# A language-model tower: constants ahead of the gathers, weights turned one stage earlier, score buffers cleared one at a time

## The chip, the cores and the metric

The kernel runs on 1 core of a Trainium2 chip. The time is that of one execution on the device, in microseconds (us). Five engines work beside each other: TensorE (PE; PEld is its weight load), VectorE (DVE), ScalarE (ACT), GpSimd (POOL) and SyncE (SP), which here only issues transfers. Each runs its own queue in order and waits on semaphores.

## The reference

2048 tokens (4 batches of 512, width 256) pass an embedding and two layers. The change lies in the first two steps:

```python
# embedding: four tables of widths 256, 64, 16, 4; each token is in one of them
for i in range(4):
    mask = (flat >= left) & (flat < right)
    e = einsum('td,pd->tp', tables[i][idx], projs[i])
    out = out + where(mask[:, None], e, 0.0)
h = out * 256 ** 0.5
# stick-breaking attention, 16 heads of 16
x = layernorm(h);  q, k, v = x @ Wq.T, x @ Wk.T, x @ Wv.T
logits = einsum('bhid,bhjd->bhij', q, k) * 16 ** -0.5
att = exp(log_z + re_cum_log_beta)      # from log_sigmoid and a reversed cumulative sum
h = h + ((att @ v) + (1 - att.sum(-1)) * v) @ Wo.T
```

Then come a mixture of 8 experts (top 2), an attention layer with 8 heads, and two layers of local attention with a gated feed-forward.

## The kernel before

The tokens lie in 16 tiles of 128 (`NT`), four to a batch (`T` = 4, `B` = 4). The program is a row of blocks, one per stage; all engines meet at the end of each.

**Embedding** (`consts_and_embedding`). VectorE makes a row number for each token, and which table it is in (`index`, up to 13). GpSimd gathers each tile's rows of a joined table with one indirect DMA (L201), sixteen in all, and then makes the constants: six memsets (L204 to L209: `ident_bf`, `scan_floor`, `window_mask`, `half`, `one_row`, a column of `xT`) and four selects (L211 to L219), which count up `made` to 10. After that it computes the normalization's `pow` (L153) of batches 0 to 2. ScalarE waits for all ten constants (`made`), then copies the identity into `ident` (L259), and TensorE waits for that. Per tile VectorE multiplies the gathered row by the table masks (`feat`, four operations, L246), TensorE transposes it with `ident` (L296), ScalarE copies it (L269, L271), TensorE projects it (L287) and ScalarE scales it into `h` (L263). In the queue of VectorE the statistics (L134, L137, L139) and the normalization (L146, into `ca_all`, called `xn_all`) of batches 0 to 2 stand behind the `feat` of tiles 7, 11 and 15. SP issues the loads of the ids, of `proj_w` and of six tensors of the next stage (L195; 256, 256, 512, 512, 256 and 5 KB) one behind the other.

**Attention** (`stick_breaking`). Its large tiles lie in `big`, one after the other; what no longer fits there gets a buffer of its own. GpSimd first waits for the six weights and turns the query and key weights in eight copies into `wqk` (L481), takes the `pow` of batch 3, clears the two buffers `u` and writes their ones (L486, L490), makes constants of the routing (L491 to L499), and then computes `dxT` (`slope`, L505) for the batch. Twelve pieces of a batch (`x0`, `x1`, `q0`, `q1`, `k0`, `k1`, `u0`, `v0` to `v2`, `u1`, `v3`) are made by TensorE and written by ScalarE; for batch 0 all twelve come first, and those of later batches are spread over the steps of the batch before. TensorE waits for `weights_turned`, ScalarE for the four clearings (`u_cleared`) ahead of its table load and first piece:

```python
act.wait_ge(u_cleared, 4)
act.wait_ge(loaded_sb, 16 * 6)
act.preload_act_table(ACT.Sigmoid)
for k in range(NP):
    piece(0, k)
```

Then 64 steps of four heads each run: logits (L795), sigmoid (L711), scan on VectorE (L635), transposes (L810), copies (L722), weighted sums (L826). Beside them SP fills `xs` and `ys` in DRAM (`moe_in`, `moe_out` in the profile) with zeros; GpSimd waits for that only when it scatters, in the last batch. The rest of the program is not touched.

Of the kernel before, what the change touches and what calls it, by code (L numbers as in the profile page):

```python
# [13 lines left out]
P = 128  # L14
# [30 lines left out]
def program(nc, ids, emb, proj, sb_wq, sb_wk, sb_wv, sb_wv2, sb_wo2, kinds, router, w13, w2, ca_wq, ca_wk, ca_wv, ca_wo,  # L45
            w_gates, rms_w, trig, wqkv, qk_scale, ffn_wo, ln_g, ln_b, w1, b1, w2f, b2, xs, ys, out):
    with ExitStack() as ctx:
# [30 lines left out]
        big = sb("big", [P, MOE_E * (C * 2 * MOE_F + MOE_F // P * D)])  # L78

        def sem(name):  # L80
# [6 lines left out]
                    for view, w in zip(sb_views(sb_w), [sb_wq, sb_wk, sb_wv2, sb_wo2, sb_wv])] + [(row_kind[:, :], kinds)]  # L87
# [3 lines left out]
                             window_mask, half, one_row, xT, xn_all, sb_norm, sb_loads, loaded_sb)  # L91
# [5 lines left out]
        stick_breaking(nc, bank, h, pause, half, sb_norm, ident, scan_floor, xn_all, xn, xT, sb_w, big, row_kind,  # L97
# [59 lines left out]
def consts_and_embedding(nc, sb, bank, ids, emb, proj, proj_w, h, ident, ident_bf, scan_floor,  # L157
                         window_mask, half, one_row, xT, xn_all, norm, weights, loaded_sb):


    with ExitStack() as ctx:
# [18 lines left out]
        made = sem("made")  # L180
# [8 lines left out]
        with nc.Block() as block:  # L189
            @block.sync  # L190
            def _(sp):
                sp.dma_start(ids_sb[:, :], ids).then_inc(ids_in, 16)
                sp.dma_start(proj_w[:, :, :], proj.rearrange("c p n -> p c n")).then_inc(proj_in, 16)
                for dst, src in weights:
                    sp.dma_start(dst, src).then_inc(loaded_sb, 16)  # L195

            @block.gpsimd
            def _(pool):
                pool.wait_ge(index, 12)
                for t in range(NT):  # L200
# [3 lines left out]
                pool.memset(ident_bf[:], 0.0).then_inc(made, 1)  # L204
                pool.memset(scan_floor[:], 0.0).then_inc(made, 1)
                pool.memset(window_mask[:], 0.0).then_inc(made, 1)
                pool.memset(half[:], -0.5).then_inc(made, 1)
                pool.memset(one_row[:], 1.0).then_inc(made, 1)
                pool.memset(xT[:, :, 0:1], 0.0).then_inc(made, 1)  # L209
                pool.wait_ge(made, 6)  # L210
                pool.affine_select(out=ident_bf[:], in_=ident_bf[:], compare_op=ALU.not_equal, fill=1.0,  # L211
                                   base=0, pattern=[[-1, P]], channel_multiplier=1).then_inc(made, 1)
# [8 lines left out]
                pool.wait_ge(made, 10)  # L221
                norm.on_pool(pool, half, range(B - 1))
# [55 lines left out]
            def _(pe):  # L278
                pe.wait_ge(made, 11)
# [33 lines left out]
def stick_breaking(nc, bank, h, pause, half, norm, ident, scan_floor, xn_all, xn, xT, sb_w, big, row_kind,  # L313
# [13 lines left out]
    with ExitStack() as ctx:  # L327
        taken = [0]

        def st(name, shape):  # L330
            size = int(np.prod(shape[1:]))
            if taken[0] + size > big.shape[1]:
# [25 lines left out]
        wqk = st("wqk", [P, 2 * C, D])  # L358
# [44 lines left out]
        weights_turned = sem("weights_turned")  # L403
# [42 lines left out]
        with nc.Block() as block:  # L446
# [19 lines left out]
            def _(pool):  # L466
# [9 lines left out]
                pool.wait_ge(loaded_sb, 16 * 6)  # L476
                for k, w in enumerate([wq, wk]):
                    for c in range(C):
# [1645 lines left out]
```

## Time and profile before

| | us |
|---|---|
| median of 3 runs | 1678.05 (1677.59 to 1681.43) |
| the profiled execution's own time | 1681.38 |
| its span in the profile | 1679.4 |
| PE busy | 1518.1 (90%) |
| DVE, ACT, POOL busy | 945.3, 842.5, 441.9 |
| mean granted TensorE clock | 0.962 |

The span is what the profiler saw of the instructions; the execution's own time is 2.0 us longer. A busy TensorE is not one at its peak, since matmuls are pipelined. Idle time of an engine matters where the engine that everything waits for is the one that idles.

### The profile page before, as it was taken

The page shows a single profiled execution, that of the slowest core. Times are in us where ns is not written, and L with a number is a line of the kernel's source. Part 1 is how long each engine was busy: PE and PEld are TensorE (multiplying, and loading weights), DVE is VectorE, ACT ScalarE, POOL GpSimd, SP SyncE. Part 2 cuts the span into 40 slices and gives each one's busy share as a digit, 9 for nine tenths or more (in the row PEclk, how much of TensorE's full clock was granted, in tenths as well). Part 3 has the DMA queues.
Part 4 walks back from the last instruction along what each step waited for, and adds up shares of the span by engine and source line. Part 5 has one row for each costly group of instructions (what it writes and reads, how often), then busy time and mean ns, then how long its engine had stood idle before and what let it go on. Part 6 is the DMA issues. An engine that isn't in the chain of part 4 may idle for free.

```text
span 1679.4 us, 27060 instructions
## 1 busy us (share of the span) xinstructions
PE 1518.1 (90%) x9146; PEld 958.0 (57%) x9146; DVE 945.3 (56%) x2599; ACT 842.5 (50%) x2040; POOL 441.9 (26%) x316
## 2 busy tenths in 40 slices
PE   3799999982999994799998988999999999999988
PEld 2456666662566663456665655565656565655654
DVE  2468888882111121566567587575656665757541
ACT  1378778650222221366665654646564646464632
POOL 4201231434001002500001344242433334343200
PEclk9899999985999997899999999999999999999998
DMA  5599000406111121250000000000000000000000
GB/s 104 180 348 319 2 1 1 149 30 231 48 45 45 49 90 44 72 184 14 9 5 14 23 32 4 4 4 4 4 2 4 16 4 17 4 29 4 29 13 19
DMA packets 73594, 92.40 MB, mean 55 GB/s; under 512 B 6351, under 2 KB 64789, under 8 KB 73461
## 3 DMA queue, kind: packets, MB, share of 16 engines
q1 hardware_dynamic: 67748, 75.07, 13.4%
q0 software_dynamic: 5712, 15.61, 3.3%
q8 instruction: 78, 1.28, 0.3%
q14 instruction: 56, 0.45, 0.1%
HBM read 39.68 MB, written 48.89 MB: 53 GB/s over the span
## 4 chain that ended last, share of the span: by engine, by line
PE 43%; DVE 9%; issue 4%; ACT 3%; POOL 1%; DMA 0%; ACTq 0%; DVEq 0%; POOLq 0%
PE pair L2002 9%; PE pair L1970 6%; PE pair L1886 5%; PE pair L1917 5%; PE pair L1897 4%; PE pair L1985 3%; PE pair L1937 3%; PE pair L2010 3%; DVE local_prob L1506 2%; DVE xn L1564 2%; ACT local_prob L1680 2%; PE pair L1979 1%; PE pair L1943 1%; DVE sb_w L1523 1%; DVE local_prob L1485 1%
## 5 line engine op out<-in xcount | busy, mean ns | idle before, releaser
L635 DVE TENSOR_TENSOR_SCAN sb_prod<-big,scan_floor 128x128 f32<-128x128 f32 (+3 forms) x256 | 208.5, 879 | 39.6 <-ACT big L711 23.3
L1689 ACT ACTIVATE local_probT<-pair 128x512 f32<-128x512 f32 x192 | 111.4, 593 | 208.7 <-PE pair L1897 207.7
L1680 ACT ACTIVATE local_prob<-local_prob,local_neg_max 128x256 f32<-128x256 f32 (+3 forms) x384 | 190.2, 500 | 22.5 <-DVE local_neg_max L1485 22.1
L1393 POOL TENSOR_TENSOR local_rnorm<-local_norm_sq,half 128x16 f32<-128x16 f32 x32 | 93.2, 2912 | 383.5 <-DVE local_norm_sq L1537 383.5
L2002 PE MATMUL pair<-local_probT,big 128*128 128x512 f32 (+1 forms) x352 | 162.1, 612 | 3.2 <-ACT local_probT L1767 3.2
L1069 PE MATMUL pair<-big,moe_x_inT 128*128 x312 | 149.0, 601 | 0.6 <-ACT moe_x_inT L1034 0.6
L1897 PEld LDWEIGHTS pair<-ident,local_prob 128*128 128x128 f32 x768 | 86.3, 142 | 69.9 <-issue 53.9
L1897 PE MATMUL pair<-ident,local_prob 128*128 128x128 f32 x768 | 118.4, 281 | 4.4 <-DVE local_prob L1501 2.5
L1506 DVE TENSOR_TENSOR local_prob<-local_prob,local_inv 128x512 f32<-128x512 f32 (+1 forms) x128 | 118.9, 929 | 4.4
L1014 DVE TENSOR_TENSOR moe_hidden<-pair,moe_act_gate 128x512 f32<-128x512 f32 x39 | 27.0, 692 | 161.7 <-PE pair L1069 161.7
L2002 PEld LDWEIGHTS pair<-local_probT,big 128*128 128x128 f32 (+1 forms) x352 | 65.9, 194 | 87.8 <-issue 74.2
L711 ACT ACTIVATE big<-pair 128x128 f32<-128x128 f32 (+3 forms) x256 | 98.4, 446 | 32.0 <-PE pair L795 28.7
L1917 PEld LDWEIGHTS pair<-local_probT,big 128*64 128x64 f32 x1440 | 78.3, 138 | 62.2 <-issue 46.2
L1485 DVE CUSTOM_DVE_ANT_0 local_prob<-pair,window_mask 128x256 f32<-128x256 f32 (+1 forms) x256 | 84.4, 384 | 49.7 <-PE pair L1886 49.7
L1917 PE MATMUL pair<-local_probT,big 128*64 128x128 f32 x1440 | 102.9, 283 | 8.5 <-ACT local_probT L1689 8.5
L722 ACT ACTIVATE sb_prodT<-pair 128x512 f32<-128x512 f32 x160 | 93.1, 611 | 34.8 <-PE pair L810 33.5
L1047 ACT ACTIVATE moe_act_gate<-pair 128x512 f32<-128x512 f32 x39 | 23.3, 597 | 172.3 <-PE pair L1069 172.3
L810 PE MATMUL pair<-ident,sb_prod 128*128 128x128 f32 x640 | 97.5, 283 | 5.8 <-DVE sb_prod L635 4.0
L810 PEld LDWEIGHTS pair<-ident,sb_prod 128*128 128x128 f32 x640 | 72.5, 143 | 50.4 <-issue 23.5
L2010 PE MATMUL pair<-big,local_hidden 128*128 128x256 f32 (+1 forms) x384 | 95.2, 391 | 1.0 <-DVE local_hidden L1591 1.0
L1970 PE MATMUL pair<-big,xT 128*128 128x512 f32 x192 | 90.5, 594 | 1.5 <-ACT local_xT_odd L1736 1.5
L1970 PE MATMUL pair<-big,local_xT_odd 128*128 128x512 f32 x192 | 90.8, 595 | 0.0
(235 smaller groups left out, 2799.9 us busy)
## 6 DMA issues: line engine op xcount, KB each, us to landing
moe_in<-sb_zero SPq DMA_DIRECT2D x1, 17280.0 KB, 54.3
moe_out<-sb_zero SPq DMA_DIRECT2D x1, 17280.0 KB, 104.1
big<-w SPq DMA_DIRECT2D x8, 1024.0 KB
moe_x_in<-moe_in SPq DMA_DIRECT2D x39, 128.0 KB, 2.0
moe_out<-moe_y_out POOLq DMA_DIRECT2D x39, 128.0 KB, 2.0
big<-w SPq DMA_DIRECT2D x8, 512.0 KB
big<-wqkv SPq DMA_DIRECT2D x2, 1536.0 KB, 7.4
big<-w SPq DMA_DIRECT2D x4, 640.0 KB
```

What stands on the lines that cost most here:

```text
L635: dve.tensor_tensor_scan(prod[s % 2][:, qd, 0:w][:, ::-1], keep[s % 2][:, qd, 0:w][:, ::-1], scan_floor[:, N - w:N][:, ::-1], 0.0, ALU.mul ...
L810: last = pe.transpose(ps_t[no % 2][:, n * P:(n + 1) * P], prod[s % 2][:, qd, c * P:(c + 1) * P], ident[:])
L1069: last = pe.matmul(ps[j % 2][:], x_inT[j % 2][:, c * P:(c + 1) * P], w.rearrange("p e f -> p (e f)"), start=(c == 0), stop=(c == C - 1))
L1485: last = dve.tensor_tensor_reduce(prob(a)[:, hd, 0:m * P], pairs[k][:, hd % 2, 0:m * P], mask, -1.0, -MASKED, ALU.add, ALU.min, accum_out= ...
L1506: dve.tensor_tensor(p, p, inv[:, a % 2, mine].unsqueeze(2).to_broadcast([P, 2, width]), ALU.mult).then_inc(scaled, 1)
L1680: last = act.activation(own, own, ACT.Exp, bias=neg_max[:, a % 2, hd:hd + 1], scale=-1.0, accum_out=sums[:, a % 2, hd:hd + 1])
L1689: act.activation(probT[:, k, :], RING[SLOT["t", no] % 3], ACT.Copy).then_inc(turned_sb, 1)
L1897: last = pe.transpose(ps[:, i * P:(i + 1) * P], prob(a)[:, hd, c * P:(c + 1) * P], ident[:])
L1917: last = pe.matmul(bank[4][i * CA_D:(i + 1) * CA_D, ch * P:(ch + 1) * P], values[key][:, hd * CA_D:(hd + 1) * CA_D], probT[:, block // 4, ...
L1970: last = pe.matmul(ps, xTs[n // T % 2][:, c, at:at + P], w["wqkv"][:, n // NT, c, k * INNER:(k + 1) * INNER], start=(c == 0), stop=(c == C ...
L2002: last = pe.matmul(ps[0:wide, :], w["w1"][:, j // B, c, at:at + wide], nT[:, c, :], start=(c == 0), stop=(c == C - 1))
L2010: last = pe.matmul(ps[:, 0:D], hidden[0:rows, f, t * P:(t + 1) * P], w["w2"][0:rows, j // B, f, :], start=(f == 0), stop=(f == FC - 1))
```

## The change

- GpSimd makes `ident_bf` and `half` ahead of the gathers, with a semaphore of their own (`ident_made`); the other constants come after the gathers and the `pow` of batch 0.
- The copies of the query and key weights move from the attention's head into the embedding, behind the `pow` of batch 1. `wqk` moves to the tail of `big`.
- SP's six weight loads wait until the gather of tile 4 has landed.
- In the attention GpSimd clears `u[0]`, computes the first `slope`, takes the `pow` of batch 3, and clears `u[1]` after that. ScalarE waits for a buffer's clearing where it writes into it, no longer at its head.

```diff
@@ program
+        wqk = big[:, big.shape[1] - 2 * C * D:].rearrange("p (c n) -> p c n", c=2 * C)
@@ consts_and_embedding, sync
                 sp.dma_start(proj_w[:, :, :], proj.rearrange("c p n -> p c n")).then_inc(proj_in, 16)
+                sp.wait_ge(rows_in[T], 16)
                 for dst, src in weights:
                     sp.dma_start(dst, src).then_inc(loaded_sb, 16)
@@ consts_and_embedding, gpsimd
+                pool.memset(ident_bf[:], 0.0).then_inc(ident_made, 1)
+                pool.memset(half[:], -0.5).then_inc(ident_made, 1)
+                pool.wait_ge(ident_made, 2)
+                pool.affine_select(out=ident_bf[:], in_=ident_bf[:], compare_op=ALU.not_equal, fill=1.0,
+                                   base=0, pattern=[[-1, P]], channel_multiplier=1).then_inc(ident_made, 1)
                 pool.wait_ge(index, 12)
                 for t in range(NT):
                     pool.indirect_dma_start(
...
-                pool.memset(ident_bf[:], 0.0).then_inc(made, 1)
+                norm.on_pool(pool, half, [0])
                 pool.memset(scan_floor[:], 0.0).then_inc(made, 1)
                 pool.memset(window_mask[:], 0.0).then_inc(made, 1)
-                pool.memset(half[:], -0.5).then_inc(made, 1)
                 pool.memset(one_row[:], 1.0).then_inc(made, 1)
                 pool.memset(xT[:, :, 0:1], 0.0).then_inc(made, 1)
-                pool.wait_ge(made, 6)
-                pool.affine_select(out=ident_bf[:], ...).then_inc(made, 1)
+                pool.wait_ge(made, 4)
...
-                pool.wait_ge(made, 10)
-                norm.on_pool(pool, half, range(B - 1))
+                pool.wait_ge(made, 7)
+                norm.on_pool(pool, half, [1])
+                pool.wait_ge(loaded_sb, 16 * len(weights))
+                for k, wide in enumerate(wq_and_wk):
+                    for c in range(C):
+                        for g in range(D // P):
+                            at = slice(g * P, (g + 1) * P)
+                            pool.tensor_copy(wqk[:, k * C + c, at].rearrange("p (q r d) -> p q r d", r=2, d=SB_D),
+                                             wide[:, c, at].rearrange("p (r q d) -> p q r d", r=2, d=SB_D)
+                                             ).then_inc(turned_w, 1)
+                norm.on_pool(pool, half, [2])
+                pool.wait_ge(turned_w, 2 * C * (D // P))
@@ consts_and_embedding, scalar
-                act.wait_ge(made, 10)
+                act.wait_ge(ident_made, 3)
                 act.wait_ge(index, 1)
-                act.activation(ident[:], ident_bf[:], ACT.Copy).then_inc(made, 1)
+                act.activation(ident[:], ident_bf[:], ACT.Copy).then_inc(ident_made, 1)
@@ consts_and_embedding, tensor
-                pe.wait_ge(made, 11)
+                pe.wait_ge(ident_made, 4)
@@ stick_breaking
-            if taken[0] + size > big.shape[1]:
+            if taken[0] + size > big.shape[1] - 2 * C * D:
...
-        wqk = st("wqk", [P, 2 * C, D])
@@ stick_breaking, gpsimd
-                pool.wait_ge(loaded_sb, 16 * 6)
-                for k, w in enumerate([wq, wk]):
-                    (the eight copies)
-                norm.on_pool(pool, half, [B - 1])
-                for k in range(2):
+                def clear_u(k):
                     pool.memset(u[k], 0.0).then_inc(u_cleared, 1)
-                pool.wait_ge(u_cleared, 2)
-                for k in range(2):
+                    pool.wait_ge(u_cleared, 2 * k + 1)
                     ones_u = u[k][0:1, 0, :].rearrange("p (h e) -> p h e", e=SB_PAD)[:, :, SB_D:]
                     pool.memset(ones_u, 1.0).then_inc(u_cleared, 1)
...
+                clear_u(0)
+                slope(0)
+                norm.on_pool(pool, half, [B - 1])
+                clear_u(1)
                 pool.iota(numbers_i[:], pattern=[[1, MOE_ROW]], base=0, channel_multiplier=0).then_inc(consts, 1)
...
-                slope(0)
                 for s in range(STEPS + OUT_AT):
@@ stick_breaking, scalar
                     else:
+                        act.wait_ge(u_cleared, 2 * min(b, 1) + 2)
                         for t in range(2):
...
-                act.wait_ge(u_cleared, 4)
                 act.wait_ge(loaded_sb, 16 * 6)
@@ stick_breaking, tensor
                 pe.wait_ge(loaded_sb, 16 * 6)
-                pe.wait_ge(weights_turned, 2 * C * QG)
```

## Rows read from the trace of the kernel before

**Rows 1.** The page, parts 1 and 6: engines; the second fill (issue, KB, us to landing).

```profile
PE 1518.1 (90%) x9146; PEld 958.0 (57%) x9146; DVE 945.3 (56%) x2599; ACT 842.5 (50%) x2040; POOL 441.9 (26%) x316
...
moe_out<-sb_zero SPq DMA_DIRECT2D x1, 17280.0 KB, 104.1
```

**Rows 2.** The windows of the first 91 us: busy us (instructions) by engine, granted clock, DMA.

```profile
0.00:26.81 26.81, 0.00 (x0) 0.00 (x1) 2.89 (x21) 1.59 (x2) 17.71 (x30) 1.00 0.80 157
26.81:60.51 33.70, 29.81 (x144) 24.66 (x144) 20.31 (x95) 14.29 (x48) 3.07 (x3) 1.00 0.02 5
60.51:70.43 9.92, 1.09 (x9) 0.86 (x9) 7.30 (x17) 2.37 (x3) 8.40 (x20) 0.65 0.86 284
70.43:90.97 20.54, 19.10 (x48) 9.66 (x48) 0.00 (x0) 10.46 (x18) 1.89 (x1) 0.92 1.04 348
```

**Rows 3.** The waits of 0 to 100 us: in total, times, longest.

```profile
ACT ident L259 <- POOL window_mask L219: 23.9, 1, 23.9
...
ACT L758 <- POOL big L490: 7.8, 1, 7.8
```

**Rows 4.** The timeline of 0 to 27 us: start, us, instruction, idle before.

```profile
4.08 1.17 POOL L201 DMA_INDIRECT gathered<-emb,row_i  x1 [3.44 <-DVE in_table L239]
4.48 0.47 SPq L195 DMA_DIRECT2D row_kind<-kinds  x1
...
11.98 1.49 DVE L246 TENSOR_SCALAR feat<-gathered,in_table 128x256 f32<-128x256 f32 x8 [8.12 <-DMA gathered<-emb,row_i]
13.06 0.95 POOL L201 DMA_INDIRECT gathered<-emb,row_i  x1 [0.30 <-issue]
...
24.14 0.55 POOL L205 MEMSET scan_floor<- 128x512 f32 x1
...
25.38 0.29 POOL L211 TENSOR_SCALAR_AFFINE_SELECT ident_bf<-ident_bf 128x128 bf16<-128x128 bf16 x1 [0.24 <-POOL xT L209]
```

**Rows 5.** The timeline of 60 to 87 us: the head of the second stage.

```profile
60.51 1.94 POOL L481 COPY big<-sb_w 128x128 f32<-128x128 f32 x8 [2.67 <-POOLq L189]
...
63.79 3.54 POOL L486 MEMSET big<- 128x2048 f32 x2
63.87 4.91 DVE L146 TENSOR_SCALAR ca_all<-h,sb_norm_moments,sb_norm_scale 128x256 f32<-128x256 f32 x4 [1.12 <-POOL sb_norm_scale L153]
...
68.00 1.28 ACT L758 ACT_TABLE_LOAD   x1 [7.78 <-POOL big L490]
...
69.29 1.08 ACT L730 ACTIVATE xT<-pair 128x512 f32<-128x512 f32 x2
...
70.43 8.77 PE L853 MATMUL pair<-xT,big 128*128 128x512 f32 x16 [6.75 <-ACT xT L730]
...
80.76 5.32 PE L857 MATMUL pair<-xT,sb_w 128*128 128x512 f32 x12
```

**Rows 6.** The tile of the gathers: landing times.

```profile
DMA to landing us min/median/max: 5.8/7.1/7.8
```

**Rows 7.** DMA issues, us to landing: the last weight load; the gather of tile 2.

```profile
row_kind<-kinds SPq DMA_DIRECT2D x1, 5.0 KB, 8.3
...
gathered<-emb,row_i POOLq DMA_INDIRECT x1, 6.4
```

**Rows 8.** The timeline of 26 to 52 us: the chain and its first pause.

```profile
28.35 2.93 PE L287 MATMUL pair<-proj_w,featT 128*128 128x256 f32 x6
...
34.15 0.79 DVE L246 TENSOR_SCALAR feat<-gathered,in_table 128x256 f32<-128x256 f32 x4 [1.33 <-PE pair L296]
...
38.76 1.46 PE L287 MATMUL pair<-proj_w,featT 128*128 128x256 f32 x6
...
40.27 1.04 POOL L153 TENSOR_TENSOR sb_norm_scale<-sb_norm_square,half 128x4 f32<-128x4 f32 x1 [13.86 <-DVE sb_norm_square L139]
...
41.35 1.38 DVE L146 TENSOR_SCALAR ca_all<-h,sb_norm_moments,sb_norm_scale 128x256 f32<-128x256 f32 x4 [1.24 <-POOL sb_norm_scale L153]
...
43.49 0.55 PE L296 MATMUL pair<-ident,feat 128*128 128x128 f32 x3 [1.64 <-DVE feat L246]
```

More of the change, by code:

```diff
@@ L90, in program @@
         consts_and_embedding(nc, sb, bank, ids, emb, proj, proj_w, h, ident, ident_bf, scan_floor,
-                             window_mask, half, one_row, xT, xn_all, sb_norm, sb_loads, loaded_sb)
+                             window_mask, half, one_row, xT, xn_all, sb_norm, sb_loads, loaded_sb, sb_views(sb_w)[0:2], wqk)
         share, slot = sb("moe_share", [P, 2, NT]), sb("moe_slot", [P, 2, NT], I32)
@@ L96, in program @@
         loaded_w, scattered = sem("loaded_w"), sem("scattered")
-        stick_breaking(nc, bank, h, pause, half, sb_norm, ident, scan_floor, xn_all, xn, xT, sb_w, big, row_kind,
+        stick_breaking(nc, bank, h, pause, half, sb_norm, ident, scan_floor, xn_all, xn, xT, sb_w, wqk, big, row_kind,
                        loaded_sb, xs, ys, router, router_w, share, slot, tile_e, tile_at, w13, w2, W13, W2, loaded_w, scattered)
@@ L157, in consts_and_embedding @@
 def consts_and_embedding(nc, sb, bank, ids, emb, proj, proj_w, h, ident, ident_bf, scan_floor,
-                         window_mask, half, one_row, xT, xn_all, norm, weights, loaded_sb):
+                         window_mask, half, one_row, xT, xn_all, norm, weights, loaded_sb, wq_and_wk, wqk):
     with ExitStack() as ctx:
@@ L179, in consts_and_embedding @@
         rows_in = [sem(f"rows_in{t}") for t in range(NT)]
-        made = sem("made")
+        made, ident_made, turned_w = sem("made"), sem("ident_made"), sem("turned_w")
         index = sem("index")
@@ L310, in sb_views, with stick_breaking @@
     return views
-def stick_breaking(nc, bank, h, pause, half, norm, ident, scan_floor, xn_all, xn, xT, sb_w, big, row_kind,
+def stick_breaking(nc, bank, h, pause, half, norm, ident, scan_floor, xn_all, xn, xT, sb_w, wqk, big, row_kind,
                    loaded_sb, xs, ys, router, router_w, share, slot, tile_e, tile_at, w13, w2, W13, W2, loaded_w, scattered):
@@ L401, in stick_breaking @@
         R_ALL = R_SLOT + 1
-        weights_turned = sem("weights_turned")
         u_cleared, zero_made = sem("u_cleared"), sem("zero_made")
@@ L499, in _ @@
                 pool.memset(going_on[:, :, 0:1], 0.0).then_inc(consts, 1)
-                def slope(b):
-                    pool.wait_ge(piece_done, piece_no(b, "x1"))
-                    if b >= 1:
-                        pool.wait_ge(piece_ps, piece_no(b - 1, "u1"))
-                    pool.tensor_tensor(dxT, xT[:, :, 0:N], xT[:, :, 1:N + 1], ALU.subtract).then_inc(dx_done, 1)
                 def weigh_v(b, i):
```

13 lines of the change are left out of this document (5 added, 8 removed).

## The prediction

> **What bounds the kernel now.** I read the page first [rows 1]: TensorE is busy 90% of the span, so what counts is where it is not. The windows of the first 91 us [rows 2] show it: nothing for 26.81 us, nearly full to 60.51, nothing but 1.09 us of work to 70.43, and then work under a clock granted at 0.92. The list of waits [rows 3] names what stands ahead of each hole. ScalarE waits 23.9 us for the last mask that GpSimd makes at L219, and only then copies the identity that TensorE needs. Later ScalarE waits 7.8 us until GpSimd has cleared `u` (L490). The timeline tells why GpSimd is late: its queue holds sixteen gathers, from 4.08 us on at 0.95 + 0.30 = 1.25 us each, to 24, and only then the constants; VectorE had had tile 0 at 11.98 [rows 4]. In the second stage it holds eight copies (L481), a `pow` and four memsets, and ScalarE's wait for all four stands ahead of its table load and of everything else [rows 5]. Both holes are idle time of the engine that sets the pace, so what is taken from them comes off the end, unless it turns into another wait. After 91 us the edit changes nothing in the code: the fill of `xs` and `ys` starts at the head of the second stage in both kernels, and what follows is ordered by semaphores alone, so I let it move as a block.
>
> **First stage: the identity ahead of the gathers.** GpSimd now makes `ident_bf` and `half` first: two memsets of under 0.55 us, a wait of 0.24 and a select of 0.29 [rows 4], done by about 1.8 us. The row numbers are ready for the gathers only at 4.08, so the gathers move by nothing, and ScalarE has the identity by 3. TensorE's first wait is then for tile 0. Gathers take 5.8 to 7.8 us to land [rows 6]; the first, which VectorE took up at 11.98, had the 7.8, with six weight loads in flight. The weights now wait for tile 4, so tile 0 should land sooner: I take 6.3, near the quick end, hence 10.4 us. Its `feat` takes half of 1.49 [rows 4], so TensorE starts at 11.3 with 0.1 for the handover, **15.5 us earlier** than 26.81 (14.0 with a landing of 7.8, 16.0 with 5.8).
>
> From there the stage of before took 60.51 - 26.81 = 33.7 us for sixteen tiles, with two pauses of TensorE, of 1.6 us each, in which VectorE normalizes a batch ahead of the next `feat` (the first is in [rows 8]). Three things in it change.
>
> - Tiles 0 to 3 were all there before. Now they come 1.25 us apart, tile 1 at about 11.9 and tile 2 at about 13.1, where the chain wants them at about 12 and 12.5. TensorE begins at half speed anyhow (the first projection took 2.93 us and later ones 1.46, though the granted clock of that stretch reads 1.00 [rows 2, 8]), so little is lost: **+0.5** (0 to 2).
> - GpSimd's `pow` for batch 0 stands behind the last gather, at 24. It was wanted at 40.27 [rows 8], now at 40.27 - 15.5 + 0.5 = 25.3. The margin is 1.3 us: nothing.
> - The constants that followed the gathers while VectorE slept now follow the `pow` of batch 0, and the eight copies follow that of batch 1. In both places VectorE's four `ca_all` operations (L146) start the moment that `pow` ends, and they are on the chain, since TensorE waits for the `feat` behind them. One row prices this: at 63.87, behind the same `pow`, these four started with GpSimd's two memsets and took 4.91 us [rows 5], where elsewhere they take 1.38 [rows 8]: 3.53 more, the length of both memsets (3.54). So a run of GpSimd instructions back to back holds this operation to its end. After batch 0 the run is the memsets, 24.14 to 25.14 in before [rows 4]: **+1.0**. After batch 1 it is the eight copies, 1.94 [rows 5]: **+1.9**. Lowest, VectorE slips in: 0. Highest, three selects of 0.29 hold it too, and the longer pauses of TensorE (about 2.6 and 3.5 us) let its clock fall to the 1.2 GHz level, which at the start cost some 2 us (2.93 against 1.46, and a little less in the second tile).
>
> The Trainium skill ("SBUF — State Buffer", section "SBUF: two separate sides") says that VectorE in a two-port mode and GpSimd take the shared port pair as an exclusive lock, for one whole instruction. That the loser stands still, the 4.91 us agree. By a lock of one instruction VectorE would get in after the first memset and the first copy, 0.55 + 0.24 us instead of 2.9, and the time would be about 1655. The row, over two memsets, speaks for the whole run, and I go by the row.
>
> The waits added to queues: SP's for tile 4 (at about 15.8 us) holds the six loads and nothing else of this stage. The last of them landed at 4.48 + 8.3 = 12.8 [rows 4, 7], some 11 us after the first was issued; from 15.8 they land near 27, and GpSimd's copies want them at about 35. GpSimd's wait for them holds the copies, the `pow` of batch 2 (wanted at about 44) and the stage's end. The stage ends at 11.3 + 33.7 + 0.5 + 2.9 = 48.4 instead of 60.51: **12.1 us earlier**.
>
> **Second stage: its head.** Neither TensorE's wait for the copies nor ScalarE's for the clearing is left: the table load (1.28) and the two copies into `xT` (1.08) run from the stage's head, TensorE's transposes (1.09) under the table load. From table load to first q matmul took 70.43 - 68.00 = 2.43 us [rows 5]; with 0.3 for the start the matmul stands 2.7 after the head, where it stood 70.43 - 60.51 = 9.92. **-7.2** (to -6.4 if first instructions come 1.1 late; no row shows TensorE or ScalarE starting a stage without a wait). The sixteen matmuls of q and k took 8.77 us and twelve like ones of v, at 80.76, took 5.32 [rows 5]: the clock had fallen (0.65 granted in the idle stretch, 0.92 in the next [rows 2]). With an idle time of about 1.3 us instead of 6.75 it should not fall: 16 x 0.44 = 7.1, **-1.7** (0 if it falls all the same).
>
> What covers the rest: `u[0]` is clear 2.1 us after the head, and `slope(0)` (1.89, GpSimd's only work in 70.43 to 90.97 [rows 2]) follows `x1`, so `dxT` is there 4.6 us after the head; TensorE wants it at 2.7 + 7.1 = 9.8. The `pow` of batch 3 comes at about 5.6, VectorE's four operations then stand under the clearing of `u[1]`, to about 9, and the routing's constants are made by 10. VectorE did nothing in 70.43 to 90.97 [rows 2]; its first scan is now wanted at about 22 after the head: 12 us of cover. ScalarE's new wait for `u` is at `u0`, past 9. The 104 us fill [rows 1] may start 1.8 us later against the head, since VectorE's memset of `zero` can stand under the first clearing; only the last batch wants it. The new place of `wqk` costs nothing: the two `keep` fill the room before it exactly, and the same tiles stay outside `big`.
>
> **Sum.** 15.5 - 0.5 - 1.0 - 1.9 + 7.2 + 1.7 = 21.0 us. The profiled execution took 1681.38 (span 1679.4 and 2.0 around it), so a like profile of the new kernel should say 1660; the median of the runs, 3.3 below that execution, goes from 1678.05 to **1657**. A run of this kernel can be told from no change at about 0.3%, 5 us.
>
> **Rivals.**
>
> - *The lock costs nothing, or one instruction.* The row that prices it is of memsets, and of one place. 1678.05 - 23.9 = 1654, 0.8 more at one instruction each. Chance 0.25.
> - *Gathers wait for the weights.* 1797 KB take 5.3 us at the fill's 348 GB/s [rows 2]; put wholly ahead of tile 5 they land it at about 22.4 instead of 17.1, and the chain wants it at 34.15 - 15.0 = 19.2 [rows 8]: 3.2 us, 1660. For it: the first gather's 7.8. Against it: tile 2, still among the loads, took 6.4 [rows 7]. Chance 0.10.
> - *The clock falls in a pause, or the second stage starts cold or late.* 2 to 4.5 us more, 1659 to 1662. For it: 6.75 us of idleness did it once. Chance 0.10.
> - *VectorE starves the gathers.* `feat` now runs while GpSimd issues. If each gather were held for one tile's 0.79 us of `feat`, fifteen would end 11.9 later, at 35.9, and the `pow` of batch 0, wanted at 25.3, stands behind them: 10.6 lost, 1667.6. Against it: the issue at 13.06 took 0.95 with `feat` beside it to 13.47, and the idle 0.30 ahead of it [rows 4]. The Trainium skill (same page and section) has this as descriptor starvation by two-port operations; that row does not bear it out. Chance 0.05.
> - *Given back later*: the attention, under the same fill, is paced by something that does not move. Nothing in it waits for the fill before the last batch. About 1676; chance 0.03.
> - *Slower: the weights come late.* They share the engines with the gathers, and GpSimd waits for them ahead of the `pow` of batch 2, with the stage's end behind. It costs from a landing at about 46 on, and takes all of the 21 us at 67, a transfer of 51 us where 11 was seen. From there on 1683 and more; chance 0.02.
>
> The forecast has 0.45, and its own range is 1655 to 1660. For eight in ten I take in the free lock with the quickest landing and no loss to arrivals (1678.05 - 24.9, near 1653) and, above, the fallen clock with slow gathers (near 1665). Faster 0.95, within 0.3% 0.03, slower 0.02.
>
> **What the new profile would show.** TensorE's first transpose at 10.8 to 12.4 us; gathers still 1.25 us apart; `ca_all` groups of about 2.4 and 3.3 us, at about 26 and 35; the weights landed by 28; the second stage's head near 48; the first q matmul under 3 us after it, at 0.44 us per matmul; the first scan near 70. The prediction is wrong if a gather comes later than `feat` asks for it from tile 4 on, if the `pow` of batch 0 starts well after 25.5, or if the clock falls in the pauses.

## The result and the profile after

The changed kernel takes 1657.28 us (median of 4 runs, 1653.52 to 1658.19) where the kernel before, beside it, takes 1679.47 (1677.59 to 1681.43): a ratio of 0.9859, interval 0.9845 to 0.9873, some 22 us or 1.4%. The forecast of 1657, and its range, hold. It was formed from the median of 1678.05 of three runs; the fourth brings that to 1679.47. The changed kernel was timed again in two later sets of runs, at 1661.31 and 1659.24; over its twelve runs the median is 1658.5. Its profiled execution took 1658.19, with a span of 1656.6.

TensorE's busy time is what it was [rows 1], in a shorter span (the page's part 1):

```profile
PE 1517.1 (92%) x9146; PEld 956.9 (58%) x9146; DVE 945.2 (57%) x2599; ACT 842.7 (51%) x2040; POOL 444.3 (27%) x316
```

The windows of the first 70 us answer to [rows 2]:

```profile
0.00:8.80 8.80, 0.00 (x0) 0.03 (x1) 2.20 (x17) 1.59 (x2) 4.33 (x11) 1.00 0.30 76
8.80:47.23 38.43, 30.61 (x144) 25.21 (x144) 22.26 (x99) 14.30 (x48) 19.51 (x31) 0.91 0.43 96
47.23:49.70 2.47, 1.10 (x9) 0.89 (x9) 2.08 (x10) 2.37 (x3) 2.12 (x3) 1.00 0.31 85
49.70:70.00 20.30, 19.13 (x48) 9.57 (x48) 3.40 (x7) 10.24 (x18) 6.21 (x11) 0.92 1.05 347
```

TensorE's first idle stretch shrank from 26.81 to 8.80 us, and the second from 9.92 to about 2.5. But the stretch between grew from 33.70 to 38.43 us, and its granted clock is 0.91 where it was 1.00. The last stretch still has 0.92, as before: the fall of the clock that the prediction took away is there. The timeline of the embedding, against [rows 4, 8]:

```profile
4.28 1.16 POOL L208 DMA_INDIRECT gathered<-emb,row_i  x1 [2.57 <-DVE in_table L253]
...
7.87 0.79 DVE L260 TENSOR_SCALAR feat<-gathered,in_table 128x256 f32<-128x256 f32 x4 [3.80 <-DMA gathered<-emb,row_i]
...
8.80 0.87 PE L310 MATMUL pair<-ident,feat 128*128 128x128 f32 x3 [8.80 <-DVE feat L260]
...
18.93 0.95 DVE L260 TENSOR_SCALAR feat<-gathered,in_table 128x256 f32<-128x256 f32 x4 [1.30 <-DMA gathered<-emb,row_i]
...
21.64 0.19 DVE L140 TENSOR_SCALAR sb_norm_square<-sb_norm_moments 128x4 f32<-128x4 f32 x1
...
23.39 0.95 POOL L208 DMA_INDIRECT gathered<-emb,row_i  x1 [0.30 <-issue]
24.36 1.05 POOL L154 TENSOR_TENSOR sb_norm_scale<-sb_norm_square,half 128x4 f32<-128x4 f32 x1
25.38 0.52 POOL L212 MEMSET scan_floor<- 128x512 f32 x1
25.45 1.63 DVE L147 TENSOR_SCALAR ca_all<-h,sb_norm_moments,sb_norm_scale 128x256 f32<-128x256 f32 x4 [3.62 <-POOL sb_norm_scale L154]
...
27.99 0.90 PE L310 MATMUL pair<-ident,feat 128*128 128x128 f32 x3 [5.11 <-DVE feat L260]
...
28.69 2.77 PE L301 MATMUL pair<-proj_w,featT 128*128 128x256 f32 x6
...
35.08 1.03 POOL L154 TENSOR_TENSOR sb_norm_scale<-sb_norm_square,half 128x4 f32<-128x4 f32 x1 [7.30 <-DVE sb_norm_square L140]
...
36.07 2.37 POOL L232 COPY big<-sb_w 128x128 f32<-128x128 f32 x8
...
38.52 0.55 PE L310 MATMUL pair<-ident,feat 128*128 128x128 f32 x3 [1.44 <-DVE feat L260]
```

And the head of the attention, against [rows 5]:

```profile
47.23 1.28 ACT L764 ACT_TABLE_LOAD   x1 [0.27 <-PEq L190]
...
47.42 1.06 PE L854 MATMUL pair<-ident,ca_all 128*128 128x128 f32 x8 [0.87 <-PEq L190]
...
49.66 8.84 PE L859 MATMUL pair<-xT,big 128*128 128x512 f32 x16 [1.18 <-ACT xT L736]
...
71.36 4.15 DVE L641 TENSOR_TENSOR_SCAN sb_prod<-big,scan_floor 128x128 f32<-128x128 f32 x12 [14.97 <-ACT big L717]
```

How to read the two together, stretch by stretch, with the prediction's figure behind each (gains positive, us):

| term | predicted | measured | from |
|---|---|---|---|
| TensorE starts earlier | 15.5 | 18.0 | 26.81 to 8.80 |
| first eight tiles, start to transposes of tile 7 | -0.5 | +1.0 | 13.25 to 12.29 |
| statistics of batch 0 later against tile 7 | 0 | -0.7 | 0.06 to 0.74 |
| `pow` of batch 0 waits for the gathers | 0 | -2.4 | ready 21.83, begun 24.36; 0.15 of that there before too |
| constants beside VectorE (`pow` to tile 8) | -1.0 | -0.4 | 3.22 to 3.63 |
| clock after the first pause | 0 | -2.0 | 8.27 to 10.53, less the next term |
| copies beside VectorE (`pow` to tile 12) | -1.9 | -0.2 | 3.19 to 3.44 |
| head to first q matmul | 7.2 | 7.5 | 9.92 to 2.43 |
| q matmul to first logits | 1.7 | -0.1 | 20.54 to 20.62 |
| **first logits earlier** | **21.0** | **20.7** | 90.97 to 70.28 |

The figures before that are not in the rows shown there (tile 7's transposes at 40.06, the statistics ready at 40.12, the `pow` of batch 1 at 48.57, tile 12's transposes at 51.76, the first logits at 90.97) are from the timeline of before, as are those of after that are left out here (21.09, 70.28). The first logits come 20.7 us earlier, and a mark 17 us further on, the first sum of a query tile, 108.43 to 87.73, does too: the head of the attention's steps moved as a block. The sum was right within 0.3 us while eight of its nine terms were off, by 0.6 to 2.5.

The table is of one execution. In the two other profiles of the changed kernel (shown below) the first eight tiles took 14.49 and 12.57 us and the statistics of batch 0 were ready at 23.35 and 21.77, yet the `pow` began at 24.38 and 24.28, as here: the sixteen gathers ahead of it set that time.

The spans differ by 22.8 us, 2.2 more than these 20.7. They come off where the edit changes nothing: 1.0 in the last 60 us, and 1.4 near 1050 us. The windows there, of the kernel before and, at the same instructions, of the changed one:

```profile
1050.00:1070.00 20.00, 17.70 (x74) 9.55 (x75) 9.43 (x28) 14.99 (x31) 7.11 (x3) 0.91 0.00 1
1029.30:1049.30 20.00, 17.49 (x77) 9.43 (x78) 9.63 (x29) 15.50 (x32) 7.12 (x3) 1.00 0.00 0
```

The granted clock is 0.91 and 1.00. In the two other profiles of the changed kernel it fell there as well. Their first sums come 19.8 and 19.6 us earlier than before, and their spans are 19.6 us shorter. So these 2.2 us are scatter between executions, and not a gain of the edit.

### The profile page after: what moved, and what is told of

It reads as the page before. It is cut to its first block, busy times and chain, and to the rows that moved or that the text cites. A ratio compares the mean times of both kernels' runs of the same rounds, so it can differ in the third digit from the quotient of the medians.

```text
span 1656.6 us, 27068 instructions
## 1 busy us (share of the span) xinstructions
PE 1517.1 (92%) x9146; PEld 956.9 (58%) x9146; DVE 945.2 (57%) x2599; ACT 842.7 (51%) x2040; POOL 444.3 (27%) x316
## 4 chain that ended last, share of the span: by engine, by line
PE 43%; DVE 10%; issue 4%; ACT 3%; POOL 1%; DMA 0%; ACTq 0%; DVEq 0%; POOLq 0%
PE pair L2007 9%; PE pair L1975 6%; PE pair L1891 5%; PE pair L1922 5%; PE pair L1902 4%; PE pair L1990 3%; PE pair L1942 3%; PE pair L2015 3%; DVE local_prob L1511 2%; DVE xn L1569 2%; ACT local_prob L1685 2%; PE pair L1984 1%; PE pair L1948 1%; DVE sb_w L1528 1%; DVE local_prob L1490 1%
## 5 line engine op out<-in xcount | busy, mean ns | idle before, releaser
L728 ACT ACTIVATE sb_prodT<-pair 128x512 f32<-128x512 f32 x160 | 93.2, 611 | 34.5 <-PE pair L816 33.2
```

## The experiments

Theory A, formed from this table: what the embedding gave back, it gave back to the order of GpSimd's queue (a `pow` behind the last gather) and to the clock that the longer pause lets fall. Theory B is the prediction's: it is GpSimd's short instructions that hold VectorE. Each expectation says what A and B stand for in its run. Times are medians, with the ratio to the kernel before, run beside them in the same set. Runs of one set share a chip; the first four experiments are the first set; the changed kernel once more, the filled gap, the long clearings and the constants first are the second; the changed kernel a third time, the constants first again and the filled pauses are the third.

**The `pow` ahead of the last two gathers.**

```diff
                 for t in range(NT):
+                    if t == 14:
+                        norm.on_pool(pool, half, [0])
                     pool.indirect_dma_start(
...
-                norm.on_pool(pool, half, [0])
```

> The changed kernel with one move: GpSimd takes the pow of batch 0 ahead of the gathers of tiles 14 and 15, no longer behind the last gather. Theory A (the queue behind the gathers): in the changed kernel VectorE had the statistics ready at 21.83 us and the pow began at 24.36, TensorE paused 5.1 us instead of 1.6 and its clock fell. Then the pow should begin at about 21.9, the pause be about 1.7 us, the projection behind it take 1.46 us instead of 2.77, and the second stage's head come at about 42 instead of 47.2: about 1652. Theory B (the lock: constants right behind the pow hold VectorE, as the prediction had it): the moved pow saves only the queueing where the lock leaves it, the head comes at 46 to 47 and the time is about 1656.

1656.73 us, ratio 0.9868 (0.9852 to 0.9883). The timeline of its first pause:

```profile
22.24 1.04 POOL L154 TENSOR_TENSOR sb_norm_scale<-sb_norm_square,half 128x4 f32<-128x4 f32 x1 [0.58 <-DVE sb_norm_square L140]
...
24.63 3.72 DVE L261 TENSOR_SCALAR feat<-gathered,in_table 128x256 f32<-128x256 f32 x12
...
26.87 0.55 PE L311 MATMUL pair<-ident,feat 128*128 128x128 f32 x3 [3.05 <-DVE feat L261]
```

The `pow` begins at 22.24, as theory A has it, but the pause is 3.05 us and not 1.7. VectorE's twelve `feat` operations take 3.72 us instead of 2.29. Instruction by instruction, one of 128x4, started at 25.20 beside the last gather, ends at 26.81, after 1607 ns where its like take 220: with the end of the third of the constants' memsets that follow that gather (26.78). So a run of GpSimd instructions can hold VectorE through several of them, as theory B says, and this time on the chain. The clock fell behind this pause too (0.50 granted from 28.2 to 31.6). TensorE's first transposes of the next stage come at 45.06 instead of 47.42: theory A said 42, theory B 46 to 47. Both theories have a part, and neither has the head.

**No hold of the weight loads.**

```diff
-                sp.wait_ge(rows_in[T], 16)
```

> The changed kernel without SP's wait for tile 4: the six weight loads are issued at once, as before the change. Theory A: tile 0 lands 7.8 us after its issue instead of 3.6, so TensorE starts at about 12.9 instead of 8.8, but the pow of batch 0, held by the last gather, is then wanted at about 26 and waits for nothing; the pause is about 2 us, the clock does not fall, and the second stage's head comes at about 46.6 instead of 47.2: the hold of the loads is worth nothing, about 1656.7. Rival: the start of TensorE counts in full, the head comes 4 us later, about 1661.

1660.96 us, ratio 0.9875 (0.9860 to 0.9890).

```profile
12.85 1.51 PE L309 MATMUL pair<-ident,feat 128*128 128x128 f32 x6 [12.85 <-DVE feat L259]
...
24.85 1.04 POOL L154 TENSOR_TENSOR sb_norm_scale<-sb_norm_square,half 128x4 f32<-128x4 f32 x1 [0.38 <-DVE sb_norm_square L140]
...
28.57 0.55 PE L309 MATMUL pair<-ident,feat 128*128 128x128 f32 x3 [2.07 <-DVE feat L259]
```

TensorE starts at 12.85 and the `pow` of batch 0 at 24.85, waiting for nothing. Tile 8's transposes come at 28.57, against 27.99 with the hold: of the 4.05 us that the hold brings at the start, 0.6 are left eight tiles on. Theory A holds in the profile (TensorE's first transposes of the next stage at 46.98 and 47.42), but for the clock, which fell behind this pause as well (0.50 granted from 29.7 to 33.1 us). The medians, 1661.0 here and 1657.3 to 1661.3 for the changed kernel, do not tell the two apart.

**The first stage alone** (head of the attention as before, eight copies out of the embedding).

```diff
@@ consts_and_embedding, gpsimd
-                pool.wait_ge(loaded_sb, 16 * len(weights))
-                (the eight copies)
@@ stick_breaking, gpsimd
-                clear_u(0)
-                slope(0)
-                norm.on_pool(pool, half, [B - 1])
-                clear_u(1)
+                (the copies, the pow of batch 3, both clearings, later slope(0), as before)
@@ stick_breaking, scalar
-                        act.wait_ge(u_cleared, 2 * min(b, 1) + 2)
+                act.wait_ge(u_cleared, 4)
@@ stick_breaking, tensor
+                pe.wait_ge(weights_turned, 2 * C * QG)
```

> The changed kernel with the attention's head as before the change: the eight copies, the pow of batch 3 and both clearings ahead of slope, TensorE waiting for the copies and ScalarE for all four clearings. The eight copies are gone from the embedding. Theory A (the copies cost the embedding nothing, since VectorE's four operations beside them took 1.38 us in the changed kernel): the second stage's head at about 47.2 as in the changed kernel, first q matmul 9.9 us behind it, about 1664.7. Rival (the copies hold VectorE for 1.9 us as predicted, or at least for the 0.2 us by which feat grew): the head comes up to 1.9 us earlier than 47.2, about 1663.

1665.95 us, ratio 0.9910 (0.9895 to 0.9925): 14.6 us under the kernel before. In its profile the first sum of a query tile comes 14.0 us earlier than in the kernel before.

```profile
34.26 1.03 POOL L154 TENSOR_TENSOR sb_norm_scale<-sb_norm_square,half 128x4 f32<-128x4 f32 x1 [6.67 <-DVE sb_norm_square L140]
...
37.46 0.55 PE L301 MATMUL pair<-ident,feat 128*128 128x128 f32 x3 [0.83 <-DVE feat L251]
```

`pow` to tile 12 is 3.20 us without the copies, 3.44 with them, 3.19 in the kernel before. The copies cost 0.24 us and not 1.9. The stage's head does not price them: it comes at 46.22, 1.0 us earlier than with them, but the clock was down for 3.4 us behind the first pause here and for 6.8 there.

**The second stage alone.**

```diff
@@ against the changed kernel: consts_and_embedding
-                (ident_bf and half ahead of the gathers; SP's wait for tile 4)
+                (all constants and the pow of batch 0 behind the gathers, loads at once, as before)
```

> The kernel before with the other half alone: constants still behind the gathers, loads at once, but the eight copies behind the pow of batch 1 in the embedding, and the clearings one by one in the attention. Theory A: the head stays at 60.5 us, the first q matmul comes 2.4 us behind it instead of 9.9, and the sixteen matmuls of q and k still take 8.8 us, since the clock fell there in the changed kernel too: 7.4 us faster than before, about 1672. Rival (by the prediction): the clock holds with the shorter wait, 1.7 us more, about 1670; copies cost 1.9 in the embedding, about 1672 again, which the profile tells apart.

1668.72 us, ratio 0.9917 (0.9900 to 0.9934), with runs from 1662.1 to 1676.2.

```profile
51.80 2.75 PE L298 MATMUL pair<-proj_w,featT 128*128 128x256 f32 x6
...
61.80 1.28 ACT L761 ACT_TABLE_LOAD   x1 [0.26 <-PEq L190]
...
64.24 7.14 PE L856 MATMUL pair<-xT,big 128*128 128x512 f32 x16 [1.18 <-ACT xT L733]
```

The first q matmul stands 2.44 us behind ScalarE's table load, as in the changed kernel. The sixteen matmuls of q and k took 7.14 us here and 8.84 there, so that fall does not follow from the 1.18 us of idleness ahead of it, which both have. Here the clock fell in the second pause instead (2.75 us for a projection at 51.80, 1.46 elsewhere) and again at the first logits. The first scan comes at 84.23 instead of 92.06, 7.8 us earlier. From the first logits to the first sum of a query tile this run and then the changed kernel show:

```profile
83.15:103.29 20.14, 19.27 (x136) 10.97 (x140) 10.72 (x25) 13.56 (x41) 1.90 (x1) 0.83 1.04 349
70.28:87.73 17.45, 16.42 (x136) 9.24 (x140) 11.34 (x24) 13.42 (x41) 1.89 (x1) 1.00 1.04 350
```

The same work takes 2.7 us more at 0.83. So in this profile the sum comes 5.1 us earlier than before and the span is 4.8 shorter, while the median says 11.8 and single runs 4.3 to 18.4. The profiled execution was the slowest of the six, so its trace cannot show where the others gained. What the second half alone is worth in time stays open; the 7.5 us at the head are shown.

**The changed kernel once more**, twice, in the second and the third set.

> The changed kernel once more, as the yardstick for the three beside it and for how far its own clock falls differ from one execution to the next. About 1657. If the place where the clock falls (at 26 and at 50 us in its first profile) is set by the code alone, the same two places show again; if it also depends on when the execution starts, one of them moves, as the first logits stretch of the runs with one edit less or more suggests.

> The changed kernel as the yardstick of this call: 1657 to 1661. Its head at 47.2 again, whatever the places of the falls of the clock, if the queue behind the gathers sets it.

1661.31 (ratio 0.9879, 0.9858 to 0.9901) and 1659.24 us (0.9873, 0.9856 to 0.9889). The windows of the same code in three executions, first the profile above, then these two:

```profile
16.00:48.00 32.00, 24.57 (x122) 20.40 (x121) 18.90 (x83) 12.23 (x39) 14.91 (x26) 0.89 0.41 92
48.00:68.00 20.00, 18.82 (x52) 9.86 (x51) 4.83 (x15) 10.71 (x19) 7.56 (x13) 0.91 1.00 329
68.00:80.00 12.00, 9.85 (x86) 5.53 (x84) 6.99 (x17) 8.94 (x28) 1.89 (x1) 1.00 1.04 348
```

```profile
16.00:48.00 32.00, 26.15 (x132) 21.70 (x132) 19.66 (x86) 13.13 (x42) 14.73 (x26) 0.95 0.40 93
48.00:68.00 20.00, 17.92 (x53) 9.22 (x50) 4.80 (x15) 11.54 (x21) 7.53 (x13) 1.00 0.99 329
68.00:80.00 12.00, 10.92 (x72) 6.83 (x72) 5.83 (x16) 7.33 (x25) 1.89 (x1) 0.72 1.05 350
```

```profile
16.00:48.00 32.00, 25.06 (x122) 20.74 (x121) 19.17 (x85) 12.12 (x39) 14.50 (x26) 0.89 0.41 90
48.00:68.00 20.00, 18.15 (x55) 9.46 (x53) 4.94 (x16) 11.53 (x21) 7.67 (x13) 1.00 0.99 326
68.00:80.00 12.00, 10.78 (x72) 6.96 (x72) 5.83 (x16) 7.38 (x24) 1.90 (x1) 0.72 1.05 351
```

The granted clock is the third figure from the right: 0.89, 0.91, 1.00 in the first; 0.95, 1.00, 0.72 in the second; 0.89, 1.00, 0.72 in the third. One kernel loses its clock at the q and k matmuls in one execution and at the first logits in another. TensorE's first transposes of the next stage came at 47.42, 47.38 and 47.62 in the three, the first sum of a query tile at 87.73, 88.68 and 88.80. So the order of the queue sets the head, and where the clock falls adds about 1 us of scatter behind it. In the second profile tile 4's transposes came at 18.41 instead of 16.20, which put the statistics back, and still the `pow` began when the gathers were out. Its VectorE group behind that `pow`:

```profile
25.47 1.94 DVE L147 TENSOR_SCALAR ca_all<-h,sb_norm_moments,sb_norm_scale 128x256 f32<-128x256 f32 x4 [2.12 <-POOL sb_norm_scale L154]
```

Here and in the third profile (1.93 us) VectorE's four operations took longer than the 1.63 of the first. The first of the four took 978 and 971 ns, where its like take 0.41, and ended within 0.04 us of the last of GpSimd's four memsets: a run of short memsets held it to its end. `pow` to tile 8 was 3.82 us in both, 0.6 over the kernel before.

**The gap between x1 and q0 filled.**

```diff
                 for k in range(NP):
+                    if k == 2:
+                        for n in range(8):
+                            pe.transpose(ps_o[:, n % 4 * P:(n % 4 + 1) * P], xn_all[:, n % 4, 0:P], ident[:])
                     piece(0, k)
```

> The changed kernel with eight more transposes by TensorE (into a PSUM bank that is free there, results unused) between x1 and q0 of batch 0, in the 1.2 us in which it waits for ScalarE's copies. Theory A: the clock falls somewhere in the first 25 us of the attention in any case, at the q and k matmuls or at the first logits (as in the runs without the hold, with the early pow and with the second half alone, where q and k took 7.14 us and the fall came at the logits): q and k take 7.1, the first attention steps lose 1 to 2.7 instead, and the time is that of the changed kernel within 2 us. Rival (the short idleness is what makes it fall): q and k take 7.1, nothing is given back, 1.7 us faster.

1657.14 us, ratio 0.9860 (0.9844 to 0.9877), where the changed kernel beside it has 0.9879 (0.9858 to 0.9901). In its profile q and k took 7.14 us, and nothing fell at the logits (first sum of a query tile at 85.49). That is against theory A's "in any case", but one profile among executions that differ anyway does not carry it. The medians are 4.2 us apart and the intervals overlap: inconclusive.

**Two long clearings ahead of the copies.**

```diff
                 norm.on_pool(pool, half, [1])
+                for k in range(2):
+                    pool.memset(wqk_free[:, k * 2048:(k + 1) * 2048], 0.0).then_inc(extra, 1)
                 pool.wait_ge(loaded_sb, 16 * len(weights))
```

> The changed kernel with two more clearings of 128x2048 by GpSimd (of rooms that are cleared again later) between the pow of batch 1 and the eight copies. Theory A (what holds VectorE is one long instruction, or a run of memsets whose next one has been taken up before the last one ends): VectorE's four operations there take 1.4 + 3.6 = 5.0 us, as in the kernel before at 63.87, TensorE's pause grows by 3.6 to about 5, and the clock falls. Theory B (an instruction-long lock): 1.4 + 1.8 = 3.2 us. Theory C (it was the place, not the instruction): 1.4 us as beside the copies.

1663.35 us in its one execution, so without an interval.

```profile
35.04 3.54 POOL L228 MEMSET big<- 128x2048 f32 x2
35.12 4.57 DVE L147 TENSOR_SCALAR ca_all<-h,sb_norm_moments,sb_norm_scale 128x256 f32<-128x256 f32 x4 [1.22 <-POOL sb_norm_scale L154]
...
40.69 0.90 PE L313 MATMUL pair<-ident,feat 128*128 128x128 f32 x3 [4.53 <-DVE feat L263]
```

VectorE's four operations take 4.57 us, and TensorE's pause grows from 1.44 to 4.53. Instruction by instruction the first took 3609 ns, to the end of the second memset, and the next three 395 to 401, beside copies of 288 to 382 ns. Theory A's 5.0 is nearest, B's 3.2 and C's 1.4 fall, and the clock fell behind this pause (0.50 from 38.8 to 45.7 us). What was wrong in the prediction was the carrying over: long memsets hold VectorE to the end of the run; copies of 0.3 us let one VectorE operation in between each two.

**All constants ahead of the gathers, and the `pow` early.**

```diff
@@ gpsimd
                 (ident_bf, half)
-                (behind the gathers: the pow of batch 0 and the other constants)
+                (scan_floor, window_mask, one_row, xT, and their three selects)
                 pool.wait_ge(index, 12)
                 for t in range(NT):
+                    if t == 14:
+                        norm.on_pool(pool, half, [0])
                     pool.indirect_dma_start(
...
                 pool.wait_ge(turned_w, 2 * C * (D // P))
+                pool.wait_ge(made, 7)
```

> The changed kernel with the pow of batch 0 ahead of the gathers of tiles 14 and 15, and all the other constants ahead of the first gather, where GpSimd stood idle for 2.6 us and they need about 2.0. Theory A: the first gather moves by at most 0.3 us; no GpSimd instruction but two gathers stands beside VectorE in the first pause, so the pause is about 1.7 us, the clock stays, and the second stage's head comes at about 42.5 instead of 47.2: about 1652. Theory B: the gathers themselves hold VectorE when its operation falls between two of them (the feat operation of 1607 ns in the run with the early pow started beside a gather); then the pause is 2.5 to 3 us and the head comes at about 44, about 1655.

> The kernel with the constants ahead of the gathers and the early pow once more, beside the changed kernel on the same chip: 4.4 us faster by the medians of the call before, 1.7 us by the heads of the second stage in the two profiles (45.6 against 47.2). Expected 2 to 4 us faster than the changed kernel; if the order of GpSimd's queue is worth nothing, 0.

1656.89 us, ratio 0.9862 (0.9846 to 0.9878), and 1654.82, ratio 0.9850 (0.9833 to 0.9866).

```profile
3.26 0.30 POOL L217 TENSOR_SCALAR_AFFINE_SELECT window_mask<-window_mask 128x128 bf16<-128x128 bf16 x1
...
4.57 1.16 POOL L223 DMA_INDIRECT gathered<-emb,row_i  x1 [1.02 <-DVE in_table L254]
...
23.37 1.04 POOL L154 TENSOR_TENSOR sb_norm_scale<-sb_norm_square,half 128x4 f32<-128x4 f32 x1 [1.31 <-DVE sb_norm_square L140]
...
26.61 0.55 PE L311 MATMUL pair<-ident,feat 128*128 128x128 f32 x3 [1.78 <-DVE feat L261]
```

The last select ends at 3.56, 1.0 us before the first gather, which moves from 4.28 to 4.57 (VectorE's index operations ran beside them). `pow` to tile 8 is 3.24 us, the 3.22 of the kernel before, and the pause 1.78; this time VectorE was held by no gather. The next stage's first transposes come at 45.75 and 44.71 instead of 47.4 to 47.6. That is later than theory A's 42.5 and theory B's 44: the statistics were ready only at 23.29 (22.26 the second time) and the clock fell behind the second pause, of 1.8 us, at 36.2 and 34.5. Against the changed kernel of the same set the medians are 4.4 us lower both times, over eight runs each 1655.9 against 1660.4: the pause is theory A's, with theory B's cure in it. The intervals of the ratios still overlap. And how much of it is the constants, and how much the early `pow`, is not shown: with the `pow` alone the ratio was 0.9868 (0.9852 to 0.9883), which does not differ from either.

**And the pauses filled.**

```diff
@@ to the kernel above: tensor
+                    if t in (8, 12):
+                        for n in range(12):
+                            pe.transpose(bank[4][:, n % 4 * P:(n % 4 + 1) * P], ident[:], ident[:])
                     pe.wait_ge(masked, t + 1)
@@ and the eight transposes between x1 and q0
```

> The kernel with the constants ahead of the gathers and the early pow, and besides twelve transposes with unused results by TensorE in each of the embedding's two pauses and eight between x1 and q0. Theory A (an execution loses its clock once or twice before 80 us, in some thin stretch, at 2 to 2.7 us each; which one differs from one execution to the next): with the thin stretches filled none is left after the first 16 us, the second stage's head comes at about 43 instead of 45.6, q and k take 7.1, and the time is 2 to 3 us under the kernel with constants first. Rival: the clock falls all the same, at the head of the stage or at the first logits, and the time is the same within 1 us.

1654.53 us, ratio 0.9852 (0.9832 to 0.9871); one of its four executions took 5338 us, three times the others, which no trace explains; the other three took 1651.8 to 1654.8.

```profile
45.25 7.14 PE L863 MATMUL pair<-xT,big 128*128 128x512 f32 x16 [0.31 <-ACT xT L740]
```

```profile
16.00:48.00 32.00, 29.72 (x167) 24.48 (x166) 20.34 (x93) 14.90 (x45) 17.22 (x22) 1.00 0.52 128
48.00:68.00 20.00, 18.02 (x79) 10.22 (x77) 6.15 (x16) 12.56 (x29) 3.51 (x10) 1.00 1.05 349
68.00:80.00 12.00, 11.50 (x84) 5.94 (x84) 8.59 (x16) 9.48 (x28) 1.89 (x1) 1.00 1.04 348
```

The clock is granted in full in all three windows; the first q matmul stands at 45.25 instead of 49.66, and the first sum of a query tile at 81.62 instead of 87.73. In the kernel above the clock had fallen behind its second pause in both profiles; with the pauses filled it did not. At that mark the profiled execution is 2.8 and 4.4 us ahead of those two, but the median is only 0.3 us under the kernel above: in time this gains nothing that can be told, and with the strange execution it is not one to ship. The version to keep is the one before, constants ahead of the gathers and the `pow` early.

## Why the prediction was right, and where not

- **The two holes and that they come off the end**: right. 26.81 and 9.92 us became 8.80 and 2.43, and marks in the attention moved by 20.7.
- **"Tile 0 should land sooner: I take 6.3, near the quick end"**: mis-sized. It landed 3.5 us after its issue. The gathers of before, 5.8 us and more, all came after the weight loads were under way; none of them was a price for a gather ahead of them, and the range of 5.8 to 7.8 taken from them was no bound.
- **"The margin is 1.3 us: nothing"** for the `pow` behind the gathers: wrong, and made wrong by the term above. TensorE began 2.5 us earlier than assumed and got through the cold tiles 1.5 us sooner, so the `pow` was wanted at 21.8 while GpSimd issues gathers to 24.3 whatever happens. The earlier start ran into the fixed end of another queue: with the loads at once TensorE starts 4.05 us later, and tile 8 comes only 0.6 us later. The `pow` ahead of the last two gathers began at 22.24.
- **"Gathers wait for the weights"**, a rival at 0.10: its mechanism is there, at a fifth of its price. Tile 7 landed late (`feat` waits 1.30 us for it at 18.93), which put the statistics 0.7 us back. The loads landed by 25.1, as wanted.
- **"A run of GpSimd instructions back to back holds this operation to its end"**: right of two long memsets (3609 ns again, where they were put in this place) and once of short ones behind a gather (1607 ns), wrong as a price for these two places. The constants cost 0.4 us, and 0.6 in the two other profiles, for 1.0: there VectorE was held to the end of the memsets, but the sum took their whole length where only what goes beyond its own 0.41 us is lost. The copies cost 0.2 for 1.9 and held nothing to their end. The one row it went by was of 1.8 us memsets. By the Trainium skill ("SBUF — State Buffer", "SBUF: two separate sides") the lock lasts one instruction. The two long memsets, the four short ones and the 1607 ns do not agree: each time VectorE stood through more than one. Beside the copies VectorE got in; its first operation there, started 0.07 us into a copy, took 413 ns, and 416 without copies, so not even a hold of one copy can be seen, while the copies grew from 287 to up to 396 ns.
- **"VectorE starves the gathers"**, a rival at 0.05: not seen. With `feat` beside them the sixteen issues kept 0.94 to 0.96 us and the 0.30 between (the first took 1.16, as before, and one 1.07), and the last began 19.1 us after the first, where it was 19.0.
- **The clock**: "it should not fall" at q and k; it fell in the profile of after (8.84 us) and not in the two others of the same kernel. Behind the first pause it fell in two of three, and behind the second in the third. All three lost it twice before 80 us. The prediction kept this for the range only, and two falls, of some 2 us each, belonged into the sum.
- **Head of the attention**, 7.2: right (7.5). VectorE's first scan had cover as worked out (71.36, with the constants done at 56.04).

Two errors of size stand against each other: 2.5 + 1.5 us too little for the start and the cold tiles and 2.3 too much for the lock, against 3.1 for the queue and tile 7 and 3.8 for the clock. That the total came out within 0.3 us is luck, and that the medians agree as well, since they differ between sets of runs by up to 4 us. By two of its own three signs the prediction is wrong: a gather came later than `feat` asked for it (tile 7), and the clock fell in the pauses. The third, the `pow` of batch 0 well after 25.5, did not show, since all of it ran earlier, though the wait that it stands for was there.

## What to carry to other kernels

When a start is moved forward, work out for every queue behind it the time at which it is free, not only whether it is free now: the gain ends at the first queue with a fixed length. An instruction that a chain waits for goes ahead of work in its queue that nobody waits for yet, and preparation goes where the queue idles, here ahead of the gathers. A price read from one pair of instructions holds for that pair; a lock measured on long memsets says nothing of short copies. A sum of many terms that comes out right is checked term by term, and against a second profile of the same kernel.

## What the runs showed of the hardware

- The first six gathers of the changed kernel landed 3.3 to 3.6 us after their issue, with issues 1.25 to 1.47 us apart. The ten after them, under way beside or behind the weight loads (issued from 13.17 on), took 4.4 to 8.4. In the kernel before, those issued up to 9 us after the last load had landed still took 6.7 to 7.7, and only the last one 5.8, though their rate was the same. With the same order of loads and gathers they took 5.3 to 6.2 in the run of the second stage alone and 4.0 to 5.1 in the run with the loads at once. Why they differ is not shown.
- The granted clock fell in executions of one kernel at different places: behind idle stretches of TensorE of 5.1, 4.9, 1.9 and 1.2 us, and at the first logits, behind one of 1.45. A fall cost 1.7 to 2.7 us. With the pauses filled it stayed at its upper level, 2.4 GHz, from 16 us to 80 in the one profile taken.
- A VectorE operation of 128x4 took 1607 ns, and ones of 128x256 took 971 to 3609, beside GpSimd's gather issue and memsets, each through more than one of them; beside copies of 0.3 us none took over 0.45.
